# A three-layer CIN in float32: one subtraction per chunk handed from GpSimd to an accumulating DMA

## The chip, the cores and the metric

The kernel runs on one core of a Trainium2 chip. The metric is the device time in microseconds (us) of one execution; lower is better.

## The reference

A compressed interaction network of three layers. Each layer multiplies every row of its input by every row of the first input, contracts the products with a weight matrix, adds a bias and applies relu. Half of the output rows of layers 1 and 2 feed the next layer, the other half are results; the results are summed over the embedding axis and contracted with a last vector.

```
r_sparse_embed (512, 32, 16);  W1 (128, 32*32);  W2, W3 (128, 32*64);  Wo (1, 256)

for (W, b), split in zip(conv_params, [True, True, False]):
    h = x.shape[1]
    z = jnp.einsum('bhd,bmd->bhmd', x, x0).reshape(B, h * x0.shape[1], D)
    xk = jax.nn.relu(jnp.einsum('oc,bcd->bod', W, z) + b[None, :, None])
    if split:
        half = xk.shape[1] // 2
        x, xk = (xk[:, :half], xk[:, half:])
    else:
        x = xk
    results.append(xk)
return jnp.sum(jnp.concatenate(results, axis=1), axis=2) @ Wo.T + bo
```

## The kernel before

The 512 x 16 = 8192 columns are cut into 16 chunks of 512. For a chunk, z is made in tiles of 128 rows x 512 columns and contracted tile by tile on TensorE, adding up in one PSUM bank per layer. Four tiles make a group. A chunk has nine groups, which this text calls **places**, by the number `pos` of the code: place 0 is layer 1, places 1 to 4 are layer 2, places 5 to 8 are layer 3. Iteration i works on layer 1 of chunk i, layer 2 of chunk i-1 and layer 3 of chunk i-2, in the order of the places; iterations 0 to 2 fill, 16 and 17 drain. A fixed order is written out by hand for each engine.

The arithmetic is float32, and a tile is contracted in one of two ways. A **native** tile is one float32 matmul, which the profile shows as two records (L990, L957). A **split** tile takes three passes in the rounded type float32r: with z = zh + zl (zh rounded, zl the rest) and W = wh + wl, the passes are wh zh (L979), wl zh (L981) and wh zl (L999). `SPLIT` says how many of the four tiles of each group are split, `BY_DVE` whether the low part of one of these (the x part) is made by VectorE instead of GpSimd; the passes of the x part have lines of their own (L985 high, L1003 low).

The path of a group: VectorE multiplies z into one of three slots of a ring (L713; the x part goes to PSUM with a second L713). ScalarE rounds it, zh (L561; L567 for the x part). GpSimd subtracts, zl = z - zh (L664); VectorE does so for the x part (L812). TensorE runs the high passes, then the natives, then counts up `front_used`, then runs the low passes and counts up `group_used`. The ring closes the path: the product of a group waits until the group three before it has passed `front_used` and has its zl. Each engine is in order.

Between these, ScalarE does in the same queue: at place 3 `a_to_psum` (L470) and `y_to_sbuf` of layer 3 (L519), at place 4 `y_to_sbuf` of layer 1 (L508, L519), at place 5 `a_to_psum` (L470) and `x_to_psum` (L464), at place 7 `a_to_psum` and `y_to_sbuf` of layer 2, at place 0 two squares (L481) and `a_to_psum`. VectorE sums the results of layers 1 and 2 at place 3 and of layer 3 at place 5 (L675), and subtracts the x part of a group behind the products of the next one. SyncE issues all loads (chunk images `load_x`, factors `load_b`) and the copies that repeat rows (`spread`).

In the filling, the groups in `NATIVE` are contracted natively in all four tiles, so that they need no zl. The factors of chunk 0 are picked by eight small matmuls (`pick_b`) and brought to SBUF by eight copies of ScalarE (`b_from_psum`).

```python
SPLIT = {1: (2,), 2: (3, 3, 3, 3), 3: (3, 4, 3, 4)}
BY_DVE = {1: (1,), 2: (1, 0, 1, 0), 3: (1, 1, 1, 1)}
NATIVE = (0, 1, 2, 3, 4, 6)
```

Of the kernel before, what the change touches and what calls it, by code (L numbers as in the profile page):

```python
# [38 lines left out]
F32 = mybir.dt.float32  # L39
# [25 lines left out]
ZX_BANK = {0: 0, 1: 1, 3: 0, 5: 0, 6: 1, 7: 0, 8: 1}  # L65
FOURTH = {6: 0, 8: 1}
X_TILE = {2: 3, 3: 3}
POOL_TILE = {1: (2,), 2: (1, 1, 1, 1), 3: (1, 0, 1, 0)}
# [8 lines left out]
NATIVE = (0, 1, 2, 3, 4, 6)  # L77
NATIVE_CUT = 2
BSLOTS = 3
XSLOTS = 2  # L80
NAT1 = GT - SPLIT[1][0]
# [8 lines left out]
def tile_places(layer):  # L90

    native = [(g, t) for g, s in enumerate(SPLIT[layer]) for t in range(GT - s)]
    split = [(g, t) for g, s in enumerate(SPLIT[layer]) for t in range(GT - s, GT)]
    return native, split


def split_part(layer, part):

    if layer == 1:
        return slice(0, sum(SPLIT[1]))  # L100
    middle = sum(SPLIT[layer][:GROUPS[layer] // 2])
    return (slice(0, middle), slice(middle, sum(SPLIT[layer])))[part]
# [71 lines left out]

def i_is(i, number):

    return isinstance(i, int) and i == number
# [52 lines left out]
def cin_kernel(nc, xt, xb, x0, pick, rep, w1, w2, w3, cols, bo, out):  # L230
    with ExitStack() as ctx:
# [3 lines left out]
        def sem(name):  # L235
# [7 lines left out]
        w_raw = {1: sb("w1_sum", [P, GT * GROUPS[1], P]), 2: sb("w2_raw", [P, GT * GROUPS[2], P]),  # L243
                 3: sb("w3_raw", [P, GT * GROUPS[3], P])}
# [21 lines left out]
        pick_sb = w_raw[3][:, 0:2, :]  # L266

        pooled12 = sb("pooled12", [P, BATCH + SAMPLES])
        pooled3 = sb("pooled3", [P, BATCH])
        terms = a_rep[2][:, 0, 0:EARLY]  # L270
# [16 lines left out]
        def psum(name, shape):  # L287
# [25 lines left out]
        pick_loaded = sem("pick_loaded")  # L313
        rep_loaded = sem("rep_loaded")
        x0_half_ready = sem("x0_half_ready")
        b0_picked = sem("b0_picked")
        b0_made = sem("b0_made")
# [3 lines left out]
        b_half_loaded = {c: (sem(f"b{c}_loaded"), sem(f"b{c}_rest_loaded")) for c in range(1, HALVED)}  # L321
# [10 lines left out]
        zl_ready = sem("zl_ready")  # L332
        zx_ready = sem("zx_ready")
        zxh_ready = sem("zxh_ready")
        zxl_ready = sem("zxl_ready")
        pick_banks = ((zx_ps[:, 0, :], zx_ps[:, 1, :], x_ps[:], y_ps[3][:]),
                      (a_ps[:, 0, :], a_ps[:, 1, :], y_ps[2][:], zx_ps[:, 0, :]))
# [25 lines left out]
        def _(sp):  # L363
# [67 lines left out]
            spread(1, 0, (1,))  # L431
# [28 lines left out]
        def _(act):  # L460
# [68 lines left out]
            def b_from_psum(half):  # L529

                for j in range(GT * half, GT * half + GT):
                    act.wait_ge(b0_picked, j + 1)
                    nc.scalar.activation(b_fac[:, j * CH:(j + 1) * CH], pick_banks[half][j % GT], ACT.Copy
                                         ).then_inc(b0_made, 1)

# [10 lines left out]
            b_from_psum(0)  # L546
            b_from_psum(1)
# [4 lines left out]
            def body(i):  # L552
                here = {step[0]: (step, k) for k, step in enumerate(steps(i))}
                for pos in positions(i):
                    if pos in here and not is_native(here[pos][0][3]):
# [5 lines left out]
                        nc.scalar.activation(zh[:, slot, 0:end - native, :], z[:, slot, native:end, :], ACT.Copy  # L561
                                             ).then_inc(zh_ready, 1)
# [10 lines left out]
                    if i_is(i, 0):  # L573
                        if pos == 0:
                            first_results()
                            round_w(2, 0)
                            a_to_psum(2, 1, 0)
                            round_w(2, 1)
# [60 lines left out]
        def _(pool):  # L639
# [13 lines left out]
            def body(i):  # L653
                for k, (pos, layer, g, q, e) in enumerate(steps(i)):
                    if i_is(i, 1) and pos == 4:
                        split_w(3, 0)
                        split_w(3, 1)
# [10 lines left out]
            iterate(pool, body, NCHUNK + 1)  # L668

        @block.vector  # L670
        def _(dve):
# [53 lines left out]
            def product(i, step, k, held):  # L725
# [15 lines left out]
                else:  # L741
# [3 lines left out]
                    if layer == 2 and i_is(c, 0):  # L745
                        dve.wait_ge(b0_made, GT * (j + 1))
                    elif layer == 2 and isinstance(c, int) and c < HALVED:
# [36 lines left out]
                if layer > 1:  # L784
                    multiply(z[:, slot, 0:end, :], factor, others[:, 0:end, :]).then_inc(z_ready, 1)
                else:
                    pool = POOL_TILE[layer][g]
                    multiply(z[:, slot, native:end, :], factor, others[:, pool:pool + end - native, :]
# [86 lines left out]
        def _(pe):  # L875
            def first_layer(weights, tiles):
# [6 lines left out]
                pe.wait_ge(b0_made, GT)  # L883
# [16 lines left out]
            def first_rows(layer, n, ready):  # L900

                pe.wait_ge(rep_loaded, 16)
                pe.wait_ge(b0_made, 2 * GT)
# [9 lines left out]
            def pick_b(half):  # L913

                for r in range(GT):
                    if half and r == GT - 1:
                        pe.wait_ge(b0_made, 1)
                    rows = slice(Q * r, Q * r + Q)
                    nc.tensor.matmul(pick_banks[half][r], pick_sb[rows, half, :], shifted[rows, XREP * CH:XT * CH],
                                     start=True, stop=True).then_inc(b0_picked, 1)  # L920

            pe.wait_ge(zeros_set, 1)
            for _ in range(2):
                nc.tensor.matmul(y_ps[2][:], pooled3[:, 0:P], pooled3[:], start=True, stop=True)
            pe.wait_ge(fields_loaded, 16)
            pe.wait_ge(pick_loaded, 16)
            pick_b(0)
            pick_b(1)

            def body(i):  # L930
                for k, (pos, layer, g, q, e) in enumerate(steps(i)):
# [7 lines left out]
                    if is_native(q):  # L939
# [5 lines left out]
                        if q == 1:  # L945
                            pe.wait_ge(b0_made, 2 * GT)
                            pe.wait_ge(z1_half_ready, 2)
                            first_rows(1, columns[1], (x_ready[1], 1)).then_inc(a_in_psum[2][0], 1)
                            for t in range(GT):
                                nc.tensor.matmul(y[:, columns[0]], weights[t], z[:, slot, t, columns[0]],  # L950
                                                 start=(t == 0), stop=False)
                        n = columns[1] if q == 1 else slice(0, CH)
                        pe.wait_ge(z_front_ready, q + 1)
# [12 lines left out]
                    if layer == 2 and i_is(i, 2) and g == 0:  # L966
                        pe.wait_ge(w_split[2], 2)
                    if layer == 3 and i_is(i, 2) and g == 1:
# [4 lines left out]
                    pool = POOL_TILE[layer][g] if by_dve else native  # L973
# [97 lines left out]
```

## Time and profile before

| | before |
|---|---|
| median of 3 runs (449.7 to 450.97) | 449.76 us |
| the profiled execution: time / span | 449.82 / 448.0 us |
| TensorE busy | 438.9 us (98%) |
| VectorE busy | 421.0 us (94%) |
| GpSimd busy | 404.6 us (90%) |
| ScalarE busy | 330.2 us (74%) |
| granted TensorE clock | 1.00 in every slice |

The span runs from the first to the last instruction of the profiled execution; 1.8 us lie around it. Shares of the span are averages over the filling, thirteen equal iterations and the draining; what happens in one iteration is read from stretches of it. A matmul's recorded duration overlaps with the next one; distances between starts tell its cost.

### The profile page before, as it was taken

The page shows a single profiled execution, that of the slowest core. Times are in us where ns is not written, and L with a number is a line of the kernel's source. Part 1 is how long each engine was busy: PE and PEld are TensorE (multiplying, and loading weights), DVE is VectorE, ACT ScalarE, POOL GpSimd, SP SyncE. Part 2 cuts the span into 40 slices and gives each one's busy share as a digit, 9 for nine tenths or more (in the row PEclk, how much of TensorE's full clock was granted, in tenths as well). Part 3 has the DMA queues.
Part 4 walks back from the last instruction along what each step waited for, and adds up shares of the span by engine and source line. Part 5 has one row for each costly group of instructions (what it writes and reads, how often), then busy time and mean ns, then how long its engine had stood idle before and what let it go on. Part 6 is the DMA issues. An engine that isn't in the chain of part 4 may idle for free.

```text
span 448.0 us, 5968 instructions
## 1 busy us (share of the span) xinstructions
PE 438.9 (98%) x1648; PEld 306.0 (68%) x1648; DVE 421.0 (94%) x405; ACT 330.2 (74%) x433; POOL 404.6 (90%) x148
## 2 busy tenths in 40 slices
PE   7897999999999999999999999999999999999998
PEld 3544677767777677777767777777777777776774
DVE  3759989999999999999999999999999999999997
ACT  4526788869688795968869687886968788685662
POOL 0354999999999999999999999999999999998995
PEclk9999999999999999999999999999999999999999
DMA  8919758576737275583727557273765824331100
GB/s 306 314 30 263 288 165 256 151 227 165 236 91 230 86 206 183 160 238 72 228 99 194 203 158 239 58 220 121 183 214 136 251 47 124 124 57 39 29 20 0
DMA packets 17441, 71.80 MB, mean 160 GB/s; under 512 B 2067, under 2 KB 2323, under 8 KB 13332
## 3 DMA queue, kind: packets, MB, share of 16 engines
q1 hardware_dynamic: 17140, 70.99, 53.8%
q10 hardware_dynamic: 288, 0.66, 0.5%
q8 instruction: 6, 0.10, 0.1%
q14 instruction: 7, 0.06, 0.0%
HBM read 55.38 MB, written 0.00 MB: 124 GB/s over the span
## 4 chain that ended last, share of the span: by engine, by line
PE 86%; DVE 6%; issue 2%; ACT 2%; POOL 2%; DMA 1%; SPq 0%; DVEq 0%; POOLq 0%
PE y_ps L990 22%; PE y_ps L999 16%; PE y_ps L979 15%; PE y_ps L981 15%; PE y_ps L985 8%; PE y_ps L1003 5%; DVE z L713 3%; PE y_ps L957 3%; POOL zl L664 2%; DMA w_raw<-pick_dram 1%; DVE a_rep L698 1%; ACT zh L561 1%; DVE zx_ps L713 1%; DVE zl L812 1%; PE a_ps L906 1%
## 5 line engine op out<-in xcount | busy, mean ns | idle before, releaser
L664 POOL TENSOR_TENSOR zl<-z,zh 128x1024 fp32r<-128x1024 f32 (+1 forms) x138 | 396.1, 2908 | 20.6 <-ACT zh L561 19.7
L713 DVE TENSOR_TENSOR z<-a_ps,b_fac 128x1536 f32<-128x1536 f32 (+3 forms) x135 | 245.3, 1823 | 12.7 <-PE a_ps L906 7.1
L561 ACT ACTIVATE zh<-z 128x1024 fp32r<-128x1024 f32 (+1 forms) x138 | 172.6, 1250 | 92.6 <-DVE z L713 92.2
L999 PE MATMUL y_ps<-zl,w_high 128*128 128x512 f32 x338 | 142.7, 518 | 1.9 <-POOL zl L664 1.9
L979 PE MATMUL y_ps<-zh,w_high 128*128 128x512 f32 x338 | 133.0, 394 | 0.6 <-ACT zh L561 0.6
L981 PE MATMUL y_ps<-zh,w_low 128*128 128x512 f32 x338 | 132.1, 391 | 0.0
L999 PEld LDWEIGHTS y_ps<-zl,w_high 128*128 128x128 f32 x338 | 63.1, 188 | 61.4 <-issue 49.1
L990 PE MATMUL y_ps<-z,w_raw 128*128 128x512 f32 x190 | 96.8, 591 | 0.0
L979 PEld LDWEIGHTS y_ps<-zh,w_high 128*128 128x128 f32 x338 | 63.5, 188 | 15.7 <-issue 1.7
L981 PEld LDWEIGHTS y_ps<-zh,w_low 128*128 128x128 f32 x338 | 63.5, 188 | 14.4 <-issue 0.2
L713 DVE TENSOR_TENSOR zx_ps<-a_ps,b_fac 128x512 f32<-128x512 f32 x89 | 61.3, 689 | 0.0
L812 DVE TENSOR_TENSOR zl<-zx_ps,zh 128x512 fp32r<-128x512 f32 x61 | 41.4, 679 | 0.0
L990 PEld LDWEIGHTS y_ps<-z,w_raw 128*128 128x128 f32 x190 | 35.7, 188 | 7.9
L470 ACT ACTIVATE a_ps<-a_rep 128x512 f32<-128x512 f32 x62 | 36.7, 593 | 2.0 <-DMA a_rep<-x_sb 2.0
L713 DVE TENSOR_TENSOR z<-x_ps,shifted 128x1024 f32<-128x1024 f32 x30 | 35.1, 1212 | 1.5 <-ACT x_ps L464 1.4
L519 ACT ACTIVATE results<-y_ps,cols_sb 64x512 f32<-64x512 f32 (+2 forms) x48 | 32.2, 673 | 5.8 <-PE y_ps L999 5.0
L567 ACT ACTIVATE zh<-zx_ps 128x512 fp32r<-128x512 f32 x61 | 35.7, 585 | 0.4
L990 PE MATMUL y_ps<-z,w_sum 128*128 128x512 f32 x60 | 28.2, 592 | 0.0
L508 ACT ACTIVATE x_sb<-y_ps,cols_sb 64x512 f32<-64x512 f32 x31 | 20.9, 675 | 6.0 <-PE y_ps L1003 3.9
L985 PE MATMUL y_ps<-zh,w_low 128*128 128x512 f32 x61 | 24.0, 394 | 0.0
L1003 PE MATMUL y_ps<-zl,w_high 128*128 128x512 f32 x61 | 23.9, 392 | 0.0
L985 PE MATMUL y_ps<-zh,w_high 128*128 128x512 f32 x61 | 23.9, 392 | 0.0
(75 smaller groups left out, 286.4 us busy)
## 6 DMA issues: line engine op xcount, KB each, us to landing
b_fac<-xb_dram SPq DMA_DIRECT2D x13, 2048.0 KB, 10.4
a_rep<-x_sb SPq DMA_DIRECT2D x62, 256.0 KB, 4.0
shifted<-xt_dram SPq DMA_DIRECT2D x15, 1024.0 KB, 6.9
b_fac<-xb_dram SPq DMA_DIRECT2D x4, 1024.0 KB, 10.4
shifted<-xt_dram SPq DMA_DIRECT2D x15, 256.0 KB, 7.9
shifted<-x_dram SPq DMA_DIRECT2D x2, 512.0 KB, 6.1
w_raw<-w_dram SPq DMA_DIRECT2D x1, 640.0 KB, 6.9
w_raw<-w_dram SPq DMA_DIRECT2D x1, 576.0 KB, 7.1
```

The source lines that it names most:

```text
L470: nc.scalar.activation(a_ps[:, half, :], a_rep[layer][:, half, :], ACT.Copy).then_inc(a_in_psum[layer][half], 1)
L561: nc.scalar.activation(zh[:, slot, 0:end - native, :], z[:, slot, native:end, :], ACT.Copy).then_inc(zh_ready, 1)
L567: nc.scalar.activation(dve_part("high", pos, slot, end - native), zx_ps[:, ZX_BANK[pos], :], ACT.Copy).then_inc(zxh_ready, 1)
L664: nc.gpsimd.tensor_tensor(zl[:, slot, 0:end - native, :], z[:, slot, native:end, :], zh[:, slot, 0:end - native, :].bitcast(F32), ALU.subtract
L713: return nc.vector.tensor_tensor(dst, factor.unsqueeze(1).to_broadcast(list(dst.shape)), others, ALU.mult)
L812: nc.vector.tensor_tensor(low, zx_ps[:, ZX_BANK[pos], :], high.bitcast(F32), ALU.subtract).then_inc(zxl_ready, 1)
L979: nc.tensor.matmul(y, wh[layer][:, w, :], zh[:, slot, t, :], start=(g == 0 and t == 0), stop=False)
L981: nc.tensor.matmul(y, wl[layer][:, w, :], zh[:, slot, t, :], start=False, stop=False)
L985: mm = nc.tensor.matmul(y, weights[layer][:, x_weights, :], dve_part("high", pos, slot, x_part), start=False, stop=False)
L990: mm = nc.tensor.matmul(y, w_raw[layer][:, (natives + splits).index((g, t)), :], z[:, slot, t, :], start=False, stop=False)
L999: mm = nc.tensor.matmul(y, wh[layer][:, w, :], zl[:, slot, t, :], start=False, stop=end_here)
L1003: mm = nc.tensor.matmul(y, weights, dve_part("low", pos, slot, x_part), start=False, stop=last)
```

## The change

Two native tiles a chunk become split ones (8 to 6): `SPLIT` of layer 2 goes from (3, 3, 3, 3) to (3, 4, 3, 3), of layer 3 from (3, 4, 3, 4) to (4, 4, 3, 4). In layer 2 the x part is with places 2 and 3 instead of 1 and 3.

Place 5 (iterations 3 to 15) leaves GpSimd and the ring: VectorE writes its three tiles to `z_added`, ScalarE writes their rounded negative to `zl_sum`, then rounds zh as before; GpSimd issues a DMA that adds `z_added` to `zl_sum`, which leaves the low part there. TensorE runs the three low passes of place 5 at place 8. Both buffers lie where raw weights were that are no longer read.

In the filling, two groups of layer 2 are no longer native and one more of layer 3 is; the picking matmuls and copies go, the factors of chunk 0 are loaded in two halves by SyncE; `load_x(1)` and the loads of w3 stand behind a `spread` that waits for layer 1; the matmul `first_rows(2)` stands ahead of two natives; and some steps of ScalarE and GpSimd are moved.

```diff
-SPLIT = {1: (2,), 2: (3, 3, 3, 3), 3: (3, 4, 3, 4)}
-BY_DVE = {1: (1,), 2: (1, 0, 1, 0), 3: (1, 1, 1, 1)}
+SPLIT = {1: (2,), 2: (3, 4, 3, 3), 3: (4, 4, 3, 4)}
+BY_DVE = {1: (1,), 2: (0, 1, 1, 0), 3: (1, 1, 1, 1)}
...
+ADDED, ADDED_USED = 5, 8
+ADDED_TILES = 3
...
-NATIVE = (0, 1, 2, 3, 4, 6)
+NATIVE = (0, 1, 2, 6, 7)
...
+def is_added(i, pos):
+
+    return pos == ADDED and (not isinstance(i, int) or 3 <= i < NCHUNK)
...
             load_x0(XREP, XT, fields_loaded)
-            sp.dma_start(pick_sb, pick).then_inc(pick_loaded, 16)
             load_x0(0, NATIVE_CUT, x0_loaded[0])
             load_x0(NATIVE_CUT, GT, x0_loaded[1])
+            sp.dma_start(cols_sb[:], cols).then_inc(cols_loaded, 16)
+            load_b_half(0, 0)
             sp.dma_start(rep_sb, rep).then_inc(rep_loaded, 16)
-            sp.dma_start(cols_sb[:], cols).then_inc(cols_loaded, 16)
             load_w(2, w2, 0)
+            load_b_half(0, 1)
             load_w(2, w2, 1)
+            spread(1, 0, (1,))
             load_x(1)
-            sp.wait_ge(b0_picked, 2 * GT)
             load_w(3, w3, 0)
             load_w(3, w3, 1)
-            sp.wait_ge(x_ready[1], 1)
-            spread(1, 0, (1,))
             load_x(2)
...
                         act.wait_ge(z_ready, q + 1)
-                        nc.scalar.activation(zh[:, slot, 0:end - native, :], z[:, slot, native:end, :], ACT.Copy
-                                             ).then_inc(zh_ready, 1)
+                        exact = z[:, slot, native:end, :]
+                        if is_added(i, pos):
+                            exact = z_added.rearrange("p (t n) -> p t n", n=CH)
+                            act.wait_ge(group_used, q - 5)
+                            nc.scalar.activation(zl_sum[:], z_added, ACT.Copy, scale=-1.0
+                                                 ).then_inc(minus_zh_ready, 1)
+                        nc.scalar.activation(zh[:, slot, 0:end - native, :], exact, ACT.Copy).then_inc(zh_ready, 1)
...
+                        if pos == 1:
+                            x_to_psum(1)
                         if pos == 4:
-                            act.wait_ge(b0_made, 2 * GT)
-                            x_to_psum(1)
                             round_w(3, 1)
...
                     slot, (native, end, by_dve) = slot_of(i, k), parts_of(i, layer, g)
+                    if is_added(i, pos):
+                        pool.wait_ge(minus_zh_ready, i - 2)
+                        nc.gpsimd.dma_start(zl_sum[:].bitcast(F32), z_added, accum_op=ALU.add).then_inc(zl_added, 16)
+                        continue
...
-                    dve.wait_ge(zl_ready, splits_before(q - RING + 1))
+                    dve.wait_ge(zl_ready, subtractions_through_slot(i, k))
                     dve.wait_ge(front_used, splits_before(q - RING + 1))
...
-                if layer > 1:
+                if is_added(i, pos):
+                    if not i_is(i, 3):
+                        dve.wait_ge(zl_added, (i - 3) * 16)
+                    multiply(z_added.rearrange("p (t n) -> p t n", n=CH), factor, others[:, 0:end, :]
+                             ).then_inc(z_ready, 1)
+                elif layer > 1:
...
+                    if i_is(i, 1) and layer == 1:
+                        first_rows(2, slice(0, CH), (x_ready[2], 1)).then_inc(a_in_psum[3][0], 1)
                     if layer == 1:
                         pe.wait_ge(z_front_ready, c + natives_before(q))
                     for t in range(native):
...
-                    if i_is(i, 1) and layer == 1:
-                        first_rows(2, slice(0, CH), (x_ready[2], 1)).then_inc(a_in_psum[3][0], 1)
                     last = g == GROUPS[layer] - 1
-                    pe.wait_ge(zl_ready, splits_before(q) + 1)
-                    for t, w in places:
+                    if pos == ADDED_USED and is_added(i, ADDED):
+                        pe.wait_ge(zl_added, (i - 2) * 16)
+                        for t in range(ADDED_TILES):
+                            nc.tensor.matmul(y, wh[3][:, splits.index((0, t)), :],
+                                             zl_sum[:, t * CH:(t + 1) * CH], start=False, stop=False)
+                    if not is_added(i, pos):
+                        pe.wait_ge(zl_ready, subtractions_before(i, k) + 1)
+                    for t, w in () if is_added(i, pos) else places:
```

## Rows read from the trace of the kernel before

**Rows 1.** Busy us of each engine in two iterations, stretch by stretch; then clock, DMA.
```profile
198.40:224.78 26.38, 26.38 (x103) 18.99 (x102) 26.04 (x26) 20.76 (x27) 25.84 (x10) 1.00 0.58 170
224.78:251.15 26.37, 26.37 (x102) 18.97 (x102) 26.03 (x26) 20.76 (x27) 25.76 (x10) 1.00 0.58 170
```
**Rows 2.** Pieces of the chain of work that ended last: start, us, what.
```profile
224.78 1.72 PE y_ps L990 x4
...
228.56 0.86 PE y_ps L990 x2
```
**Rows 3.** Timeline of TensorE, places 5 and 6 of one iteration: start, us, line, operation.
```profile
238.71 0.40 PE L979 MATMUL y_ps<-zh,w_high 128*128 128x512 f32 x1
...
240.09 1.02 PE L990 MATMUL y_ps<-z,w_raw 128*128 128x512 f32 x2
...
241.63 0.39 PE L979 MATMUL y_ps<-zh,w_high 128*128 128x512 f32 x1
...
243.47 0.86 PE L999 MATMUL y_ps<-zl,w_high 128*128 128x512 f32 x3
```
**Rows 4.** Groups of instructions by form: count, busy us, mean ns, idle before and releaser.
```profile
L664 POOL TENSOR_TENSOR zl<-z,zh 128x1536 fp32r<-128x1536 f32 x62 | 218.3, 3521 | 19.0 <-ACT zh L561 18.2
L664 POOL TENSOR_TENSOR zl<-z,zh 128x1024 fp32r<-128x1024 f32 x76 | 182.2, 2408 | 1.6 <-ACT zh L561 1.6
...
L561 ACT ACTIVATE zh<-z 128x1536 fp32r<-128x1536 f32 x62 | 92.1, 1486 | 46.9 <-DVE z L713 46.9
L561 ACT ACTIVATE zh<-z 128x1024 fp32r<-128x1024 f32 x76 | 80.4, 1058 | 45.7 <-DVE z L713 45.3
```
**Rows 5.** Timeline of VectorE in the same iteration, places 3, 4 and 6.
```profile
226.60 1.76 DVE L713 TENSOR_TENSOR z<-a_ps,b_fac 128x1536 f32<-128x1536 f32 x1
...
228.87 0.68 DVE L675 TENSOR_REDUCE pooled<-results 128x512 f32 x1
229.52 2.29 DVE L713 TENSOR_TENSOR z<-a_ps,b_fac 128x2048 f32<-128x2048 f32 x1
...
237.78 0.68 DVE L812 TENSOR_TENSOR zl<-zx_ps,zh 128x512 fp32r<-128x512 f32 x1
238.38 1.75 DVE L713 TENSOR_TENSOR z<-a_ps,b_fac 128x1536 f32<-128x1536 f32 x1
```
**Rows 6.** Timeline of ScalarE in the same iteration, places 4 to 6.
```profile
231.85 1.49 ACT L561 ACTIVATE zh<-z 128x1536 fp32r<-128x1536 f32 x1 [0.81 <-DVE z L713]
233.25 0.67 ACT L508 ACTIVATE x_sb<-y_ps,cols_sb 64x512 f32<-64x512 f32 x1
...
234.64 1.06 ACT L561 ACTIVATE zh<-z 128x1024 fp32r<-128x1024 f32 x1
235.73 0.60 ACT L567 ACTIVATE zh<-zx_ps 128x512 fp32r<-128x512 f32 x1
...
237.30 1.49 ACT L561 ACTIVATE zh<-z 128x1536 fp32r<-128x1536 f32 x1
```
**Rows 7.** Timeline of GpSimd in the same iteration, places 6 and 7 merged.
```profile
239.30 5.89 POOL L664 TENSOR_TENSOR zl<-z,zh 128x1536 fp32r<-128x1536 f32 x2
```
**Rows 8.** DMA issues: count, KB each, median us from issue to landing.
```profile
b_fac<-xb_dram SPq DMA_DIRECT2D x13, 2048.0 KB, 10.4
a_rep<-x_sb SPq DMA_DIRECT2D x62, 256.0 KB, 4.0
shifted<-xt_dram SPq DMA_DIRECT2D x15, 1024.0 KB, 6.9
```
**Rows 9.** Timeline of the filling: VectorE, then two waits of TensorE.
```profile
34.15 4.02 DVE L713 TENSOR_TENSOR z<-a_ps,b_fac 128x1024 f32<-128x1024 f32 x3 [4.53 <-PE a_ps L906]
...
39.83 0.47 PE L979 MATMUL y_ps<-zh,w_high 128*128 128x512 f32 x1 [0.64 <-ACT zh L561]
...
43.37 0.96 PE L999 MATMUL y_ps<-zl,w_high 128*128 128x512 f32 x3 [1.45 <-POOL zl L664]
```
**Rows 10.** Timeline of GpSimd in the draining, its last groups merged.
```profile
410.57 32.80 POOL L664 TENSOR_TENSOR zl<-z,zh 128x1536 fp32r<-128x1536 f32 x11 [0.81 <-ACT zh L561]
```

More of the change, by code:

```diff
@@ L80 @@
 XSLOTS = 2
+WARM = 5
 NAT1 = GT - SPLIT[1][0]
@@ L93, in tile_places @@
     split = [(g, t) for g, s in enumerate(SPLIT[layer]) for t in range(GT - s, GT)]
+    if layer == 3:
+        split.sort(key=lambda place: place[1] > 0)
     return native, split
@@ L100, in split_part @@
         return slice(0, sum(SPLIT[1]))
-    middle = sum(SPLIT[layer][:GROUPS[layer] // 2])
+    split = tile_places(layer)[1]
+    middle = 1 + max(n for n, (g, _) in enumerate(split) if g < GROUPS[layer] // 2)
     return (slice(0, middle), slice(middle, sum(SPLIT[layer])))[part]
@@ L172, in natives_before, with subtractions_before, of, subtractions_through_slot @@
     return sum(n < q for n in NATIVE) if isinstance(q, int) else len(NATIVE)
+def is_added(i, pos):
+    return pos == ADDED and (not isinstance(i, int) or 3 <= i < NCHUNK)
+def subtractions_before(i, k):
+    def of(n, count):
+        return sum(not is_added(n, step[0]) and not is_native(step[3]) for step in steps(n)[:count])
+    if isinstance(i, int) and (i < 3 or i > NCHUNK):
+        return of(i, k) + sum(of(n, PER_ITER) for n in range(i))
+    return i * (PER_ITER - 1) + (sum(of(n, PER_ITER) for n in range(3)) - 3 * (PER_ITER - 1) + of(i, k))
+def subtractions_through_slot(i, k):
+    if k >= RING - 1:
+        return subtractions_before(i, k - RING + 1)
+    earlier = steps(i - 1) if isinstance(i, int) else steps(i)
+    return subtractions_before(i, 0) - sum(not is_added(i - 1, step[0]) for step in earlier[k - RING + 1:])
 def i_is(i, number):
@@ L320, in cin_kernel @@
         z1_half_ready = sem("z1_half_ready")
-        b_half_loaded = {c: (sem(f"b{c}_loaded"), sem(f"b{c}_rest_loaded")) for c in range(1, HALVED)}
+        b_half_loaded = {c: (sem(f"b{c}_loaded"), sem(f"b{c}_rest_loaded")) for c in range(HALVED)}
         b_loaded = sem("b_loaded")
@@ L666, in body @@
                                             ).then_inc(zl_ready, 1)
-            iterate(pool, body, NCHUNK + 1)
+                if i_is(i, 1):
+                    split_w(3, 0)
+                    split_w(3, 1)
+            for i in range(NCHUNK + 2):
+                body(i)
         @block.vector
@@ L744, in product @@
                                    ].rearrange("p (j n) -> p j n", j=GT)
-                    if layer == 2 and i_is(c, 0):
-                        dve.wait_ge(b0_made, GT * (j + 1))
-                    elif layer == 2 and isinstance(c, int) and c < HALVED:
+                    if layer == 2 and isinstance(c, int) and c < HALVED:
                         dve.wait_ge(b_half_loaded[c][j], 16)
@@ L781, in product @@
                     return
-                if layer > 1:
+                if is_added(i, pos):
[4 more added lines that the diff above has]
+                elif layer > 1:
                     multiply(z[:, slot, 0:end, :], factor, others[:, 0:end, :]).then_inc(z_ready, 1)
                 else:
-                    pool = POOL_TILE[layer][g]
-                    multiply(z[:, slot, native:end, :], factor, others[:, pool:pool + end - native, :]
+                    multiply(z[:, slot, native:end, :], factor, others[:, native:end, :]
                              ).then_inc(z_ready, 1)
@@ L911, in dot @@
                                         part[rows, first:first + SAMPLES], start=start, stop=stop)
[L913 to L920, printed above, removed]
             pe.wait_ge(zeros_set, 1)
-            for _ in range(2):
+            for _ in range(WARM):
                 nc.tensor.matmul(y_ps[2][:], pooled3[:, 0:P], pooled3[:], start=True, stop=True)
[L925 to L928, printed above, removed]
             def body(i):
@@ L965, in body @@
                         pe.wait_ge(wq_made, 1)
-                    if layer == 2 and i_is(i, 2) and g == 0:
+                    if layer == 2 and i_is(i, 1) and g == 2:
                         pe.wait_ge(w_split[2], 2)
-                    if layer == 3 and i_is(i, 2) and g == 1:
+                    if layer == 3 and i_is(i, 2) and g == 2:
                         pe.wait_ge(w_split[3], 2)
                     by_pool = end - native
-                    pool = POOL_TILE[layer][g] if by_dve else native
+                    pool = native
                     places = [(t, splits.index((g, pool + t))) for t in range(by_pool)]
```

51 lines of the change are left out of this document (19 added, 32 removed).

## The prediction

> **What bounds the kernel now.** I read the busy time by iteration first [rows 1]. In 26.38 us TensorE is busy throughout, at clock 1.00; VectorE is busy 26.04 and GpSimd 25.8; only ScalarE, with 20.76, has room on average. So three engines are within 0.6 us of the period. The chain of waits then says which of them is last: in a steady iteration it holds nothing but TensorE, pieces of 0.23 us a pass and 0.86 us a native tile [rows 2]. TensorE's timeline agrees: the six high passes of place 5 take 240.09 - 238.71 = 1.38 us, 0.23 each [rows 3]. A chunk has 85 passes and 8 native tiles, and 85 p + 8 x 0.862 = 26.38 gives p = 0.229.
>
> Next I looked at how far the others run ahead, since an average says nothing of that. TensorE's low passes of place 6 start at 243.47 [rows 3]. ScalarE's rounding for place 6 ends at 237.30 + 1.49 = 238.79 [rows 6], GpSimd starts on it at 239.30, when place 5 is off its hands [rows 7], and needs 3.52 [rows 4]. Had it started at once it would have been done near 242.4: the path through place 6 has a margin of some 1.1 us, allowing 0.1 for the two semaphore steps. That margin is what the change has to live on.
>
> **The change, part by part, in a steady iteration.**
>
> TensorE: two native tiles out, six passes in. 91 x 0.229 + 6 x 0.862 = 26.03, so 0.35 us less, if nothing makes it wait. But the saving and the moved passes sit in particular places. Place 5 takes 241.63 - 238.71 = 2.92 us now [rows 3]; it will hold 9 passes (6 high, 2 of the x part, 1 low), 2.06, that is 0.86 less. Place 2 goes from 2.92 to 12 passes, 2.75: 0.17 less. Place 6 is so reached 1.03 us sooner after place 0. Place 8 becomes 0.69 longer.
>
> GpSimd: now five subtractions of 1024 columns and four of 1536, afterwards three and five, 3 x 2.41 + 5 x 3.52 = 24.8 us [rows 4], plus one DMA issue. The trace of before shows no DMA issued there; between zero and the 1.6 us that are left up to TensorE's 26.03 it doesn't set the pace of GpSimd's queue as a whole.
>
> ScalarE gets one more copy of 1536 columns, its negative of z. Behind the z of place 4 it now runs, without a gap, the rounding of place 4 (231.85), `y_to_sbuf` of layer 1 (233.25), the rounding of place 5 (234.64), its x part, `a_to_psum` and `x_to_psum` (235.73 to 237.30), and then the rounding of place 6 (237.30) [rows 6]. That one starts in the moment its product is there: VectorE left it to ScalarE late, not the other way. The new copy stands in that row, ahead of place 5: start to start such a copy costs 233.25 - 231.85 = 1.40. Place 5 is three tiles wide instead of two: 1.49 - 1.06 = 0.43 more [rows 4, 6]. So ScalarE comes to place 6 1.83 us later, counted from the product of place 4. What waits for it: TensorE's high passes of place 6 and, behind the same rounding, GpSimd's 3.52 us. An engine with a load of about 23 of 26 us is late here all the same, since its work is bunched.
>
> VectorE: the same operations in other places. With the x part at place 2, its subtraction now stands at place 3 between the product of place 3 and that of place 4. One costs 238.38 - 237.78 = 0.60. Today the product of place 3 starts at 226.60, a tenth after the natives of place 0 are done (224.78 + 1.72 = 226.50), and that of place 4 at 229.52, right behind the sum of L675 and a tenth after the natives of place 1 (228.56 + 0.86 = 229.42) [rows 2, 5]. Both are as early as the ring lets them be, so nothing can be drawn forward, and place 4 comes 0.60 later.
>
> The sum at place 6: 1.40 + 0.43 + 0.60 later, wanted 1.03 earlier, 1.1 of margin: TensorE waits 2.36 us there, in each of the 13 iterations with the added place. It is a loop, not a delay once: the next iteration's product of place 3 waits for TensorE's natives of place 0, which now come later by the wait. The period becomes 26.03 + 2.36 = 28.4 us, 2.0 more than now; thirteen of them 26.3 us.
>
> In that period the DMA is hidden. Counted from the start of place 4's rounding, GpSimd has subtracted place 4 after 1.5 + 3.5 = 5.0 us and issues the DMA (the negative ends at 1.40 + 1.39 + 1.49 = 4.3); the rounding of place 6 ends after 1.40 + 1.39 + 1.40 + 1.42 + 1.57 + 1.49 = 8.67. So 3.6 us are free for the issue. TensorE asks for the sum at place 8: the 3.6, GpSimd's 3.5 for place 6, its 4 low passes, place 7 (2.92) and 8 high passes later, some 12.8 us. The nearest rows for 768 KB: a copy of 256 KB within SBUF lands in 4.0 us, a load of 1024 KB in 6.9, one of 2048 KB in 10.4 [rows 8]. An accumulation reads both operands and writes one, at most three times the bytes: between 4 and 12 us by these rows. I take the load of 1024 KB, the nearest in size, 7 us.
>
> [...]
>
> The other new waits: VectorE's for the sum of the iteration before and ScalarE's for the group six places back are long past when reached. On GpSimd only place 6 is queued behind its wait for the negative, which ends before the rounding that place 6 wants. No cost.
>
> **Filling and draining.** In the filling TensorE waits 0.64 and 1.45 us at the second group of layer 3, for rounding and for GpSimd [rows 9]; made native it doesn't, but costs 4 x 0.86 for 12 passes, 0.69 more: 1.4 gained. VectorE waits 4.53 us for the first rows matmul of layer 2, which now stands ahead of two natives [rows 9]: up to 1.7 gained, against two groups of layer 2 that now need rounding and a subtraction of 3.52, and against loads of chunk 1 and w3 that are issued behind layer 1: about 1.4 lost. The picking goes: nothing to 1 gained. Together -1.7, between -3 and +1. In the draining GpSimd is busy without a gap for 32.8 us [rows 10] and gets one subtraction wider by 1.1: 0 to 1.1, mostly beside TensorE; 0.3. The sum is made against the profiled execution, 449.82, within 0.1 of the median: 449.8 + 26.3 - 1.7 + 0.3 = 474.7.
>
> Bounds: with the subtraction on VectorE covered (0.60 less), 0.2 more margin and the best filling, the wait is 1.56, the period 1.2 more, and the time 463. With half a us more at place 6 (the x part of place 5 is also rounded late, and VectorE waits for it), and the worst filling and draining, 2.5 more a period: 485.
>
> **The rivals.** *ScalarE's bunch is covered.* Then TensorE saves its 0.35, or VectorE's 26.04 becomes the period: 13 x 0.3 = 3.9 to 4.6 less, and the filling: 444.4. This ends on the other side. For it speaks ScalarE's average load; it needs a margin of 3.5 us at place 6, where the rows show 1.1. Chance 0.10. *Half covered*: a wait of 0.4 at place 6 eats the saving, 449; 0.04. *The DMA or its issue becomes the bound*: if the issue holds GpSimd more than 3.6 us, or the sum lands later than 12.8 us after it, each further us is one a period; 2 us make 475 + 26 = 501. The rows on landing speak against it, the issue isn't in them; 0.07. The forecast has 0.79.
>
> The range takes in the forecast with its bounds: 463 to 486. A difference of 0.3% is about what a measurement of this kernel can tell. Slower by more: 0.86; faster by more: 0.10; within: 0.04.
>
> **What would show it.** Right: period near 28.4 us; TensorE idle some 2.4 us at place 6, most of it before the low passes, released by GpSimd, some before the high passes, released by ScalarE; ScalarE without a gap from place 4 to 6; no wait at place 8. Wrong: a period near 26.1 with ScalarE idle before place 6; or TensorE waiting at place 8 for the DMA, or a gap of GpSimd at the issue longer than 3.6 us.

## The result, and the profile of the kernel after

The kernel after takes 478.65 us (median of 4 runs, 477.58 to 479.57) where the kernel before takes 449.73: 1.064 times as long, [1.0623, 1.0657]. 474.7 was predicted, and 463 to 486 as the range. The profiled execution took 479.57 us, 29.75 more than that of before, with a span of 477.8.

TensorE's timeline, at the first native of place 0 in iterations 3, 9, 10 and 15 of the kernel after (start, us, line, operation; in the kernel after L1010 are the natives, L997 and L999 the high passes, L1023 the low ones, L1017 those of the added place):

```profile
68.82 1.02 PE L1010 MATMUL y_ps<-z,w_sum 128*128 128x512 f32 x2
...
239.41 0.59 PE L1010 MATMUL y_ps<-z,w_sum 128*128 128x512 f32 x1
...
267.85 1.45 PE L1010 MATMUL y_ps<-z,w_sum 128*128 128x512 f32 x3
...
410.11 0.59 PE L1010 MATMUL y_ps<-z,w_sum 128*128 128x512 f32 x1
```

The same two points in the kernel before, iterations 3 and 15:

```profile
66.29 1.02 PE L990 MATMUL y_ps<-z,w_sum 128*128 128x512 f32 x2
...
382.86 0.59 PE L990 MATMUL y_ps<-z,w_sum 128*128 128x512 f32 x1
```

Twelve iterations lie between the two points: (410.11 - 68.82) / 12 = 28.44 us, against (382.86 - 66.29) / 12 = 26.38. So the 29.8 us of the span are 12 x 2.06 = 24.7 in these iterations, 68.82 - 66.29 = 2.5 in the filling, and 2.5 in the last iteration with the draining.

One iteration of the kernel after, busy us by engine, then clock, DMA share and GB/s:

```profile
239.41:267.85 28.44, 26.66 (x105) 19.20 (x103) 26.02 (x26) 22.84 (x29) 25.35 (x10) 1.00 0.64 171
```

Against [rows 1], VectorE has the same 26.0, GpSimd with the issue 25.35, ScalarE 2.1 more, and none of them fills 28.44 any longer. The granted clock is 1.00, the upper of its two levels (2.4 GHz). The time lies in waits, and the chain on the page, shares of the span, shows whose:

```profile
issue 27%; POOL 25%; PE 18%; DVE 14%; ACT 12%; DMA 3%; DVEq 0%; SPq 0%; ACTq 0%; POOLq 0%
```

In the kernel before a steady iteration's chain was TensorE alone [rows 2]. Now GpSimd, VectorE and ScalarE have large shares; how the engines hang together is read from their timelines. TensorE's timeline, places 4 to 6 of the iteration:

```profile
251.79 1.02 PE L1010 MATMUL y_ps<-z,w_raw 128*128 128x512 f32 x2
...
253.34 0.40 PE L997 MATMUL y_ps<-zh,w_high 128*128 128x512 f32 x1
...
255.85 0.50 PE L997 MATMUL y_ps<-zh,w_high 128*128 128x512 f32 x1 [0.26 <-ACT zh L586]
...
259.50 0.96 PE L1023 MATMUL y_ps<-zl,w_high 128*128 128x512 f32 x3 [1.52 <-POOL zl L689]
...
260.52 0.39 PE L997 MATMUL y_ps<-zh,w_high 128*128 128x512 f32 x1
```

Place 5 takes 255.85 - 253.34 = 2.51 for 9 passes and place 6 260.52 - 255.85 = 4.67 for 12. At 0.229 a pass these are 2.06 and 2.75: a wait of 0.45 for ScalarE's rounding, then one of 1.92 for GpSimd's subtraction, 2.37 together. Now ScalarE from place 4 to the first row of place 6 (L584 is the negative copy, L586 a rounding, L591 an x part; `z_added` and `zl_sum` lie in the place of raw weights, so the trace calls the former `w_raw`):

```profile
247.11 1.49 ACT L586 ACTIVATE zh<-z 128x1536 fp32r<-128x1536 f32 x1 [1.34 <-DVE z L743]
248.51 0.66 ACT L536 ACTIVATE x_sb<-y_ps,cols_sb 64x512 f32<-64x512 f32 x1
...
249.90 1.49 ACT L584 ACTIVATE zl_sum<-w_raw 128x1536 fp32r<-128x1536 f32 x1
251.29 1.47 ACT L586 ACTIVATE zh<-w_raw 128x1536 fp32r<-128x1536 f32 x1
...
254.32 1.48 ACT L586 ACTIVATE zh<-z 128x1536 fp32r<-128x1536 f32 x1
```

No gap from 247.11 to 254.32, 7.21 us; the same stretch was 5.45 in [rows 6]. The product of place 6 had been there since 252.2. GpSimd in this stretch:

```profile
252.19 0.87 POOL L684 DMA_DIRECT2D zl_sum<-w_raw  x1
255.95 18.64 POOL L689 TENSOR_TENSOR zl<-z,zh 128x1536 fp32r<-128x1536 f32 x6 [2.89 <-ACT zh L586]
```

GpSimd issues the DMA in 0.87 us and then waits 2.89 for the rounding of place 6. The loop closes on VectorE, at the products of places 3 and 4 (the row of L844 is the x part's subtraction):

```profile
241.33 1.76 DVE L743 TENSOR_TENSOR z<-a_ps,b_fac 128x1536 f32<-128x1536 f32 x1 [1.40 <-PE y_ps L1010]
...
243.60 0.68 DVE L844 TENSOR_TENSOR zl_fourth<-zx_ps,zh_fourth 128x512 fp32r<-128x512 f32 x1
...
244.79 2.28 DVE L743 TENSOR_TENSOR z<-a_ps,b_fac 128x2048 f32<-128x2048 f32 x1
...
269.76 1.76 DVE L743 TENSOR_TENSOR z<-a_ps,b_fac 128x1536 f32<-128x1536 f32 x1 [1.40 <-PE y_ps L1010]
...
271.44 0.69 DVE L743 TENSOR_TENSOR zx_ps<-a_ps,b_fac 128x512 f32<-128x512 f32 x1
```

Place 3's product waits 1.40 us for TensorE's natives of place 0, which end right before 241.33. What TensorE lost at place 6 so comes back to it in the next iteration. From start to start the loop takes 247.11 - 241.33 = 5.78 us on VectorE, 255.95 - 247.11 = 8.84 on ScalarE, 259.50 - 255.95 = 3.55 on GpSimd and 269.76 - 259.50 = 10.26 on TensorE: 28.43 together, the period.

The profiler's chain of a steady iteration leaves TensorE out. Behind place 6 it follows GpSimd's subtractions up to that of place 1 and enters VectorE at 271.15, ahead of the x part of place 3 (271.44). But VectorE has been running place 3's product since 269.76 by then, and the x part follows it by 1.68 us, as in the kernel before (226.60 and 228.28). So this path has time to spare, and the one through TensorE sets the time.

Last, the DMA issues of the page (count, KB each, us from issue to landing):

```profile
shifted<-xt_dram SPq DMA_DIRECT2D x15, 1024.0 KB, 9.4
zl_sum<-w_raw POOLq DMA_DIRECT2D x13, 768.0 KB, 12.4
...
shifted<-xt_dram SPq DMA_DIRECT2D x15, 256.0 KB, 13.0
```

The accumulating DMA takes 12.4 us, not the 7 of the prediction, and the image load beside it 9.4 instead of the 6.9 of [rows 8]. It still comes in time: the passes of place 8 that read it start at 265.31, behind the pass of 265.07, at the usual distance; 252.19 + 12.4 = 264.6 leaves some 0.7 us. The landings range from 5.8 to 13.3 us, and TensorE waits for one of the thirteen, 0.5 us.

### The profile page after: what moved, and what is told of

It reads as the page before. It is cut to its first block, busy times and chain, and to the rows that moved or that the text cites. A ratio compares the mean times of both kernels' runs of the same rounds, so it can differ in the third digit from the quotient of the medians.

```text
span 477.8 us, 6003 instructions
## 1 busy us (share of the span) xinstructions
PE 444.8 (93%) x1668; PEld 311.0 (65%) x1668; DVE 421.0 (88%) x404; ACT 355.4 (74%) x439; POOL 404.2 (85%) x149
## 4 chain that ended last, share of the span: by engine, by line
issue 27%; POOL 25%; PE 18%; DVE 14%; ACT 12%; DMA 3%; DVEq 0%; SPq 0%; ACTq 0%; POOLq 0%
POOL zl L689 24%; DVE z L743 7%; ACT zh L586 6%; PE y_ps L1010 4%; DVE zx_ps L743 3%; PE y_ps L1023 3%; PE y_ps L997 3%; PE y_ps L999 2%; DMA shifted<-xt_dram 2%; ACT a_ps L498 2%; PE y_ps L945 2%; ACT x_ps L492 1%; DMA a_rep<-x_sb 1%; DVE zl_fourth L844 1%; ACT x_sb L536 1%
## 5 line engine op out<-in xcount | busy, mean ns | idle before, releaser
L689 POOL TENSOR_TENSOR zl<-z,zh 128x1024 fp32r<-128x1024 f32 (+1 forms) x126 | 384.6, 3081 | 52.5 <-ACT zh L586 52.5
L743 DVE TENSOR_TENSOR z<-a_ps,b_fac 128x1536 f32<-128x1536 f32 (+3 forms) x121 | 222.3, 1844 | 32.8 <-PE y_ps L1010 24.7
L586 ACT ACTIVATE zh<-z 128x1024 fp32r<-128x1024 f32 (+1 forms) x126 | 166.0, 1317 | 86.8 <-DVE z L743 86.7
L997 PE MATMUL y_ps<-zh,w_high 128*128 128x512 f32 x368 | 146.5, 398 | 6.6 <-ACT zh L586 6.6
L1023 PE MATMUL y_ps<-zl,w_high 128*128 128x512 f32 x329 | 130.6, 497 | 22.2 <-POOL zl L689 22.1
L999 PE MATMUL y_ps<-zh,w_low 128*128 128x512 f32 x368 | 144.1, 392 | 0.0
L1023 PEld LDWEIGHTS y_ps<-zl,w_high 128*128 128x128 f32 x329 | 60.7, 189 | 76.4 <-POOL zl L689 38.0
L997 PEld LDWEIGHTS y_ps<-zh,w_high 128*128 128x128 f32 x368 | 69.2, 188 | 27.9 <-ACT zh L586 8.1
L999 PEld LDWEIGHTS y_ps<-zh,w_low 128*128 128x128 f32 x368 | 69.3, 188 | 15.2 <-issue 0.2
L1010 PE MATMUL y_ps<-z,w_raw 128*128 128x512 f32 x138 | 71.2, 597 | 0.0
L844 DVE TENSOR_TENSOR zl_fourth<-zx_ps,zh_fourth 128x512 fp32r<-128x512 f32 x57 | 39.0, 684 | 9.2 <-ACT zh_fourth L591 7.8
L591 ACT ACTIVATE zh_fourth<-zx_ps 128x512 fp32r<-128x512 f32 x57 | 33.3, 584 | 0.3
L1010 PEld LDWEIGHTS y_ps<-z,w_raw 128*128 128x128 f32 x138 | 26.0, 189 | 5.8
L1010 PE MATMUL y_ps<-z,w_sum 128*128 128x512 f32 x60 | 28.3, 593 | 0.0
L844 DVE TENSOR_TENSOR zl<-zx_ps,zh 128x512 fp32r<-128x512 f32 x32 | 21.8, 681 | 2.5 <-ACT zh L591 2.5
L705 DVE TENSOR_REDUCE pooled<-results 128x512 f32 (+3 forms) x34 | 22.4, 661 | 0.4 <-ACT results L547 0.4
L743 DVE TENSOR_TENSOR w_raw<-a_ps,b_fac 128x1536 f32<-128x1536 f32 x13 | 22.7, 1748 | 0.0
## 6 DMA issues: line engine op xcount, KB each, us to landing
zl_sum<-w_raw POOLq DMA_DIRECT2D x13, 768.0 KB, 12.4
```

The costliest lines, as they stand in the source:

```text
L586: nc.scalar.activation(zh[:, slot, 0:end - native, :], exact, ACT.Copy).then_inc(zh_ready, 1)
L591: nc.scalar.activation(dve_part("high", pos, slot, end - native), zx_ps[:, ZX_BANK[pos], :], ACT.Copy).then_inc(zxh_ready, 1)
L689: nc.gpsimd.tensor_tensor(zl[:, slot, 0:end - native, :], z[:, slot, native:end, :], zh[:, slot, 0:end - native, :].bitcast(F32), ALU.subtract
L743: return nc.vector.tensor_tensor(dst, factor.unsqueeze(1).to_broadcast(list(dst.shape)), others, ALU.mult)
L844: nc.vector.tensor_tensor(low, zx_ps[:, ZX_BANK[pos], :], high.bitcast(F32), ALU.subtract).then_inc(zxl_ready, 1)
L997: nc.tensor.matmul(y, wh[layer][:, w, :], zh[:, slot, t, :], start=(g == 0 and t == 0), stop=False)
```

## The experiments

Each kernel is the kernel after with the edits that are named, the main ones of them shown, except the last, which starts from the kernel before. Ratios are against the kernel before on the same chip. The distance of natives of place 0 is called the period.

**Is it the DMA?** The DMA is left out and its waits with it.

```diff
-                        pool.wait_ge(minus_zh_ready, i - 2)
-                        nc.gpsimd.dma_start(zl_sum[:].bitcast(F32), z_added, accum_op=ALU.add).then_inc(zl_added, 16)
                         continue
...
-                        pe.wait_ge(zl_added, (i - 2) * 16)
+                        pe.wait_ge(minus_zh_ready, i - 2)
```

> The changed kernel without the accumulating DMA; the sum then holds only the negative, and place 8 waits for that. My theory (ScalarE's bunch between places 4 and 6, GpSimd's subtraction of place 6 behind it): the DMA was hidden, its issue of 0.87 us in a gap of GpSimd and its landing after 12.4 us just ahead of place 8, so the period stays 28.4 us and the time 478.6, within 2 us. Rival (the DMA, its issue or its landing, sets the period): some 2 us less a period, 452.

Measured 478.89 us, 1.063 [1.0601, 1.0658], the time of the kernel after. Neither the issue on GpSimd nor the transfer costs anything as the kernel after stands.

**Is it the negative copy?** Without the DMA, and the copy in one iteration only.

```diff
-                            act.wait_ge(group_used, q - 5)
-                            nc.scalar.activation(zl_sum[:], z_added, ACT.Copy, scale=-1.0
-                                                 ).then_inc(minus_zh_ready, 1)
+                            if i_is(i, 3):
+                                nc.scalar.activation(zl_sum[:], z_added, ACT.Copy, scale=-1.0
+                                                     ).then_inc(minus_zh_ready, 1)
```

> Without the DMA and, in 12 of 13 iterations, without ScalarE's negative copy; the low part of place 5 is then wrong. My theory: ScalarE reaches place 6 sooner by the copy's 1.40 us, start to start, so each of 12 periods is 1.40 shorter, 27.0 us, and the time 478.6 - 16.8 = 462; what is left of the wait at place 6, about 1 us, stays. Rival (the copy stands in ScalarE's free time, 74% busy): no change against the run without the DMA, 478.6.

Measured 463.46 us, 1.0293 [1.0267, 1.0318]; the period is 259.16 - 232.09 = 27.07, that is 1.37 less. The copy costs nearly its whole start-to-start time of 1.40 in every iteration, though ScalarE, which runs it, is busy for only 22.8 of 28.4 us.

**The DMA without the copy.** The same edit with the DMA kept; GpSimd waits for the rounding zh instead of the negative.

```diff
-                            act.wait_ge(group_used, q - 5)
-                            nc.scalar.activation(zl_sum[:], z_added, ACT.Copy, scale=-1.0
-                                                 ).then_inc(minus_zh_ready, 1)
+                            if i_is(i, 3):
+                                nc.scalar.activation(zl_sum[:], z_added, ACT.Copy, scale=-1.0
+                                                     ).then_inc(minus_zh_ready, 1)
...
-                        pool.wait_ge(minus_zh_ready, i - 2)
+                        pool.wait_ge(group_used, q - 5)
+                        pool.wait_ge(zh_ready, splits_before(q) + 1)
```

> The changed kernel with the DMA, but without ScalarE's negative copy in 12 of 13 iterations (the DMA then adds to what an earlier iteration left; the low part of place 5 is wrong). GpSimd issues the DMA after the rounding of place 5. My theory: 462 to 464, as without both, if the sum lands in time; but the time from issue to place 8 shrinks by 1.4 us to 11.4, and a landing of 12.4 us would then make TensorE wait up to 1 us at place 8, shown there as a wait for the DMA, and the time go up to 475. Rival (the DMA is far from binding): 463 and no wait at place 8.

Measured 473.09 us, 1.0503 [1.0481, 1.0525]: not the 463.46 of the kernel that has neither. The waits of this trace (us in total, times, longest), then place 8 on TensorE's timeline:

```profile
PEld y_ps L1018 <- DMA zl_sum<-w_raw: 12.6, 10, 1.9
PE y_ps L1018 <- DMA zl_sum<-w_raw: 8.2, 10, 1.5
```

```profile
264.23 0.98 PE L1018 MATMUL y_ps<-zl_sum,w_high 128*128 128x512 f32 x3 [0.88 <-DMA zl_sum<-w_raw]
```

As soon as the copy is gone, the landing is what ends last; the last rival of the prediction is next in line. To see whether the transfer is slow by itself, the following kernel also moves the image load on SyncE behind the copies for layer 2, so that it is issued later.

```diff
-                if exists(i + 2):
-                    load_x(i + 2)
                 if exists(i - 1):
                     spread(2, i - 1)
+                if exists(i + 2):
+                    load_x(i + 2)
```

> The run with the DMA and without the negative copy, with SyncE's load of the next image moved behind its next copy, so that it is issued some 8 us after the DMA and not 1.4 us before it. The low part of place 5 is wrong as there. My theory (the sum lands late because it shares the DMA engines with that load; the same DMA lands in 6.3 us where it is issued for place 1): landing near 7 us, no wait at place 8, 463 to 464. Rival (12.4 us are the accumulation's own): landing 12 us, 473.

Measured 462.41 us, 1.0283 [1.0265, 1.03]. Its DMA issues:

```profile
shifted<-xt_dram SPq DMA_DIRECT2D x15, 1024.0 KB, 6.9
zl_sum<-w_raw POOLq DMA_DIRECT2D x13, 768.0 KB, 5.8
...
shifted<-xt_dram SPq DMA_DIRECT2D x15, 256.0 KB, 8.1
```

The accumulation lands in 5.8 us instead of 12.6, the image load in its 6.9 of before, and nothing waits for it. So the two transfers had slowed each other. Two more readings agree: without the accumulation (the first run here) the image load takes 6.7 us and its 256 KB part 8.0, and in the last two iterations of the kernel after, which load no image, the accumulation has a median of 6.4.

**The x part's subtraction on VectorE.** The x part goes from place 2 to place 1, so that no subtraction stands between the products of places 3 and 4.

```diff
-SPLIT = {1: (2,), 2: (3, 4, 3, 3), 3: (4, 4, 3, 4)}
-BY_DVE = {1: (1,), 2: (0, 1, 1, 0), 3: (1, 1, 1, 1)}
+SPLIT = {1: (2,), 2: (4, 3, 3, 3), 3: (4, 4, 3, 4)}
+BY_DVE = {1: (1,), 2: (1, 0, 1, 0), 3: (1, 1, 1, 1)}
```

> The changed kernel with the x part of layer 2 at places 1 and 3 again, as before, and the all-split group at place 1. VectorE's subtraction then stands ahead of the product of place 3, which waits for TensorE anyway, and not between places 3 and 4. My theory: place 4 is 0.60 us earlier, the period 27.8, the time 478.6 - 13 x 0.60 = 470.8. Rival (VectorE's order is covered, only ScalarE counts): 478.6.

Measured 470.63 us, 1.0446 [1.0418, 1.0474]; period 263.79 - 235.94 = 27.85. Of the 0.60 us, 0.59 come back in every iteration.

**The load of chunk 1 in the filling.** `load_x(1)` goes back ahead of the `spread` that waits for layer 1.

```diff
-            spread(1, 0, (1,))
             load_x(1)
+            spread(1, 0, (1,))
```

> The changed kernel with the load of chunk 1's image ahead of the copy that waits for layer 1, on SyncE's queue. In the changed kernel ScalarE waits 5.26 us for that image and TensorE 3.67 us behind it. My theory (the filling's loss is this order): ScalarE's rounding of place 3 is then bound by its product, some 3 to 3.5 us earlier, and the time 475 to 476. Rival (the two groups no longer native are the loss): 478.6, the wait goes to GpSimd or ScalarE.

Measured 476.14 us, 1.0571 [1.0548, 1.0594]. What goes away can be seen in the kernel after, ScalarE and then TensorE:

```profile
24.78 0.60 ACT L492 ACTIVATE x_ps<-shifted 128x512 f32<-128x512 f32 x1 [5.26 <-DMA shifted<-xt_dram]
```

```profile
26.50 0.47 PE L997 MATMUL y_ps<-zh,w_high 128*128 128x512 f32 x1 [3.67 <-ACT zh L586]
```

With the load first, ScalarE has this step at 20.48, the wait of 3.67 is 1.13, and iteration 3 reaches its natives at 65.28, which is 3.5 us earlier than the kernel after and 1.0 earlier than the kernel before. These 3.5 us lie between the two profiled executions; the medians are 2.5 apart.

**`x_to_psum` out of the row.** One 0.52 us step of ScalarE (253.80 to 254.32) goes behind the rounding of place 6.

```diff
-                    if pos == 5 and exists(i + 1):
+                    if pos == 6 and exists(i + 1):
                         x_to_psum(i + 1)
```

> The changed kernel with one step of ScalarE, the copy of chunk i+1's rows to PSUM, moved from place 5 to place 6, behind the rounding of place 6. Nothing is left out. My theory (each us of ScalarE ahead of that rounding is a us of the period): 0.52 us start to start, 13 x 0.52 = 6.8 less, 471.9. Rival (only the new copy is in the way, or GpSimd is busy then anyway): 478.6.

A miss for the most part: 475.78 us, 1.0571 [1.0547, 1.0594], with runs from 473.69 to 476.89. The profiled execution, the fastest of the four, has a period of (404.18 - 68.62) / 12 = 27.96, 0.48 less than the kernel after, so the step does sit in the row; but 13 x 0.48 = 6.2 us are not in the median. In that trace TensorE already waits for the landing of the DMA at place 8, seven times, 2.1 us in all. That the landing costs more in the other three runs would fit the kernel without the copy, but a longer filling would fit as well: among the traces with the late load of chunk 1, iteration 3 reaches its natives between 68.15 and 69.76 us. No trace of those three runs was taken, so the cause stays open.

**The added group elsewhere.** If ScalarE's row is at fault, the same DMA at place 1, where ScalarE has room, should do better (the x part is at place 1 too, as above, and the sum is used at place 4).

```diff
-ADDED, ADDED_USED = 5, 8
+ADDED, ADDED_USED = 1, 4
```

> The same hand-over to the DMA, but for place 1 (used at place 4) instead of place 5 (used at place 8), with the x part as in the run before it. ScalarE sits idle some 1.9 us ahead of the rounding of place 2 in the kernel before, so the negative of 1.40 and the wider rounding fit there. My theory: no wait at place 6, at most 0.4 us at place 2 or 6, period 26.1 to 26.5, time 449 to 455. Rival (the hand-over itself costs the time, wherever it stands): about 470.

462.68 us, 1.0273 [1.0249, 1.0296]: 8 us better than place 5 with the x part moved alike (470.63), and still a miss, since 449 to 455 was expected. The period is 261.14 - 234.09 = 27.05. The timelines of GpSimd, TensorE and VectorE show what took over:

```profile
234.41 0.82 POOL L684 DMA_DIRECT2D zl_sum<-w_raw  x1
236.83 24.66 POOL L689 TENSOR_TENSOR zl<-z,zh 128x1536 fp32r<-128x1536 f32 x8 [1.61 <-ACT zh L586]
261.41 0.88 POOL L684 DMA_DIRECT2D zl_sum<-w_raw  x1
263.88 3.52 POOL L689 TENSOR_TENSOR zl<-z,zh 128x1536 fp32r<-128x1536 f32 x1 [1.59 <-ACT zh L586]
```

```profile
253.34 0.96 PE L1023 MATMUL y_ps<-zl,w_high 128*128 128x512 f32 x3 [0.42 <-POOL zl L689]
```

```profile
257.00 1.76 DVE L743 TENSOR_TENSOR w_raw<-a_ps,b_fac 128x1536 f32<-128x1536 f32 x1 [0.44 <-PE y_ps L1010]
```

GpSimd works eight subtractions without a gap, 24.66, and issues; then it stands idle for 1.6 us until place 2 is rounded, since nothing of place 1 is there for it. 24.66 + 0.88 + 1.6 = 27.1 is the period, and TensorE waits at place 6 among others. The idle time isn't used because VectorE comes late to place 2: its product of place 1 (the row at 257.00) waits 0.44 us for TensorE's natives of place 7, which are late through the wait at place 6, and the product of place 2 follows behind it at 259.93. So this loop, too, goes through all four engines. No run here takes the wait at 257.00 away. The DMA lands in 6.3 us here.

**The parts together.** First without negative and DMA, with the x part at place 1 and the early load; then with nothing left out: x part at place 1, `x_to_psum` later, early load.

```diff
-ZX_BANK = {0: 0, 2: 1, 3: 0, 5: 0, 6: 1, 7: 0, 8: 1}
-FOURTH = {2: 0, 5: 1, 6: 0, 8: 1}
+ZX_BANK = {0: 0, 1: 1, 3: 0, 5: 0, 6: 1, 7: 0, 8: 1}
+FOURTH = {1: 0, 5: 1, 6: 0, 8: 1}
...
-            spread(1, 0, (1,))
             load_x(1)
+            spread(1, 0, (1,))
```

> Without the DMA and (12 of 13 times) without the negative copy, with the x part of layer 2 at places 1 and 3 and the first image loaded early: all that was found so far, together; the low part of place 5 is wrong. My theory (the parts add up): 463.5 - 7.8 - 2.5 = 453, period 26.4. Rival (they cover each other): above 457.

Measured 451.24 us, 1.003 [1.0018, 1.0041]; period 277.83 - 251.37 = 26.46. From 28.44 the copy takes 1.37 and the subtraction 0.6. By the prediction's terms a wait of 0.43 + 1.03 - 1.1 = 0.36 stays, with the wider rounding of place 5 in it; 26.46 - 26.03 = 0.43 did. A wait at place 6 accounts for 0.27 of that: its low passes start 269.51 - 269.01 = 0.50 behind the pass before, instead of 0.23. So even with work left out the change is no gain.

> The changed kernel, nothing left out, with three mends: x part of layer 2 at places 1 and 3, the copy of the next rows to PSUM behind the rounding of place 6, the first image loaded early. My theory: 478.6 - 7.8 - 6.3 - 2.5 = 462 if the sum lands in time; its landing of about 12 us is now longer than the 11.7 us to place 8, so TensorE may wait there, up to 466. Rival (the parts cover each other): above 470. In any case above the kernel before.

Measured 462.59 us, 1.0288 [1.0271, 1.0305]; period over twelve iterations (394.40 - 64.41) / 12 = 27.50. About 16 of the 29 us come back. The two savings of 0.6 and 0.48 would make 27.36; some of the rest is the landing, for which TensorE now waits at place 8:

```profile
PEld y_ps L1017 <- DMA zl_sum<-w_raw: 3.2, 7, 1.0
```

**Only the filling.** The kernel before, with the second group of layer 3 native in the filling and the matmul `first_rows(2)` ahead of the two natives, two of the filling edits of the change.

```diff
-NATIVE = (0, 1, 2, 3, 4, 6)
+NATIVE = (0, 1, 2, 3, 4, 6, 7)
...
-                    if layer == 3 and i_is(i, 2) and g == 1:
+                    if layer == 3 and i_is(i, 2) and g == 2:
                         pe.wait_ge(w_split[3], 2)
...
+                    if i_is(i, 1) and layer == 1:
+                        first_rows(2, slice(0, CH), (x_ready[2], 1)).then_inc(a_in_psum[3][0], 1)
                     if layer == 1:
...
-                    if i_is(i, 1) and layer == 1:
-                        first_rows(2, slice(0, CH), (x_ready[2], 1)).then_inc(a_in_psum[3][0], 1)
```

> The kernel before with two pieces of the new filling alone: the second group of layer 3 of the first chunk native too, and the matmul for the first rows of layer 2 ahead of two natives. My theory: TensorE's waits of 0.64 and 1.45 us at that group go, 0.69 is paid for native tiles, up to 1.7 gained by the matmul: 1.4 to 3 us less, 447 to 448.5. Rival (the gain is taken up by GpSimd, which sets the pace of the iterations after): 449.7.

Measured 447.12 us, 0.9938 [0.9918, 0.9957] of the kernel before: a small gain of 0.6%, and faster than both kernels. Iteration 3 reaches its natives 2.7 us sooner (63.58 against 66.29), and the period is unchanged.

## Why the prediction was right, and where not

**The steady iteration** was right in size and in place. Period 28.4 predicted, 28.44 measured; wait at place 6 2.36 predicted, 2.37 measured, 0.45 of it ahead of place 6 for ScalarE and 1.92 for GpSimd. Two of the terms were taken apart on the chip: the negative copy, 1.40 predicted, 1.37 measured; the subtraction between places 3 and 4, 0.60 predicted, 0.6 measured. Without these two 0.36 were to stay, and 0.43 did. The rest was not tested one by one, but the traces bear on it: ScalarE's row grew by 7.21 - 5.45 = 1.76, where the copy and the wider rounding were to make 1.83. The 1.03 by which place 6 was to come sooner is a count of passes, and the margin of 1.1 us has only the sum for it.

**The loop** was right: the waits at place 6 come back through VectorE's product of place 3, with 1.40 us of idle time for TensorE's natives of place 0.

**The DMA hidden: right in the outcome, mis-sized in the transfer.** The issue took 0.87 us, within the room that was named for it; that room, 26.03 - 24.8, is 1.2 us and not 1.6. The landing took 12.4, not 7. "I take the load of 1024 KB, the nearest in size, 7 us" failed because the row says nothing of a neighbour, and SyncE's image load is issued at 250.81 and 251.81, directly ahead of the DMA. With the image load later the accumulation takes 5.8, near what was taken. Of the 12.8 - 7 = 5.8 us to spare that the prediction had, some 0.7 were there, and its rival of a landing beyond the window, with a chance of 0.07, became true in the kernel without the copy.

VectorE did not hold the issue up. The Trainium skill (SBUF — State Buffer, "Who interferes with whom") states that a VectorE instruction with at most one SBUF input, outside the two-port modes, does not contend with GpSimd. The traces agree for the products, which read one input from PSUM (`a_ps`): with the added group at place 1, the issue at 234.41 took 0.82 us beside a product of 2.28 that had started at 232.87.

**The filling failed.** "Together -1.7, between -3 and +1" was +2.5 in the profiled execution, outside its own bounds; the whole range held because the steady iteration was right. The step that failed is the price of the loads issued behind layer 1, put within "about 1.4 lost": the load of chunk 1 alone costs 3.5, by the kernel with the load first (68.82 to 65.28). It is issued at 15.96 us, where the kernel before issued it at the start of the program, and ScalarE waits 5.26 us for it; ScalarE's step stands ahead of the rounding that TensorE waits for. Without that, the new filling gains 1.0. Two of its edits alone gain 2.7 (the last run), so what else is new in it costs some 1.7, an estimate; with the load first TensorE waits 1.13 us for the rounding and 1.07 for the subtraction of the two groups of layer 2 that are no longer native.

The clock is a rival here, since behind TensorE's idle 3.67 us it falls to 0.50, the lower of its two levels (1.2 GHz). The stretch from 28 to 31 us in the kernel after, then in the one with the load first (the clock is the third number from the end):

```profile
28.00:31.00 3.00, 3.00 (x7) 1.63 (x6) 2.84 (x3) 3.00 (x5) 2.35 (x2) 0.50 0.58 224
```

```profile
28.00:31.00 3.00, 1.93 (x8) 0.92 (x7) 1.64 (x2) 1.89 (x3) 3.00 (x2) 1.00 0.00 0
```

But from the pass behind that wait to the next natives of place 0 it is 36.15 - 26.50 = 9.65 us in the one and 33.27 - 23.63 = 9.64 in the other, which waits 1.07 for GpSimd instead. So up to that point the fall of the clock added nothing to the delay.

The filling is 4.2 of the 4.9 us by which the profiled execution (479.57, the slowest of the four) lies above 474.7; 0.5 more are the thirteen periods, 26.8 for 26.3. The median lies 4.0 above.

**Draining:** 0.3 predicted; 2.5 less the 2.06 of the last steady iteration, about 0.5, measured.

**The rivals.** *ScalarE's bunch is covered* and *half covered* fell: what was taken out of the bunch came back in full. *The DMA becomes the bound* fell for this kernel by 0.7 us.

## What to carry to other kernels

Count work that is added to an engine by its place in the bunch on the way to the next wait, not by the engine's average load: a copy of 1.40 us on ScalarE, which is busy for 22.8 of 28.4 us, made the period 1.37 longer. Where a wait lies in a ring, it is paid in every iteration, and time freed on another engine helps only if that engine has something ready at that place (GpSimd's idle 1.6 us with the added group at place 1). Price a transfer by the other transfers that are issued just before it, and look at what is next in line behind the limit that you remove.

## What was not expected of the hardware

- Two transfers issued within 1.4 us of each other slowed each other: the 768 KB accumulation took 12.4 us behind the image load and 5.8 apart from it; the 1024 KB part of the load 9.4 and 6.9, its 256 KB part 13.0 and 8.1.
- Issuing a DMA of 128 rows of 6 KB occupied GpSimd for 0.81 to 0.88 us (the medians of the kernels here; single ones 0.76 to 1.01).
